# Layer norms whose inverse root takes a ScalarE square root and one refining round, and an output stored in two halves

## The edit

- The inverse root of each layer norm is made in another way: ScalarE takes the square root of var + eps (one instruction of one element a partition for each tile), VectorE takes its reciprocal, and one refining round of two steps follows. The integer guess and two of the three rounds are gone. A norm has seven VectorE steps (NORM_STEPS) in place of eleven. The step that makes -(var + eps)/2 stays, and stands between the statistics and the wait for ScalarE.
- The function that ScalarE needs for this (Sqrt) is first used in an instruction of its own, after the last evacuation of the attention and before the first norm; its result (first_root) is not read.
- A column with eps is set at the start by VectorE.
- y is stored by two DMA issues, one for each row tile, each after its own tile is ready, in place of one issue after both.

```diff
--- before.py
+++ after.py
@@ -107,8 +107,7 @@
 L_VALUE = L_ADD + SECOND_ALL
 LATE_COLS = L_VALUE + 2 * P

-RSQRT_MAGIC = float(0x5F3759DF - 2 ** 30 - 2 ** 22)
-NORM_STEPS = 4 + 2 * 3 + 1
+NORM_STEPS = 7
 QUANT_STEPS = 13

 
@@ -225,7 +224,8 @@
         wt_buf, we_buf, wr_buf, wd_buf = [sb(n, [P, P]) for n in ("wt_buf", "we_buf", "wr_buf", "wd_buf")]
         stats = sb("stats", [P, QT, 6])
         mv = sb("mv", [P, QT, 2])
-        rstd, neg_half_var, nt = [sb(n, [P, QT]) for n in ("rstd", "neg_half_var", "nt")]
+        rstd, neg_half_var, nt, root = [sb(n, [P, QT]) for n in ("rstd", "neg_half_var", "nt", "root")]
+        eps_col, first_root = [sb(n, [P, 1]) for n in ("eps_col", "first_root")]
         blkmax, blkscale, blkinv = [sb(n, [P, QT * NB]) for n in ("blkmax", "blkscale", "blkinv")]

         ps = ctx.enter_context(nc.psum_tensor("ps", [P, 8, CH], F32))
@@ -267,6 +267,7 @@
         partial_read, last_full = sem("partial_read"), sem("last_full")
         xd_ready, xd_turned, xdT_ready, ffn_full = sem("xd_ready"), sem("xd_turned"), sem("xdT_ready"), sem("ffn_full")
         y_ready, y_stored = sem("y_ready"), sem("y_stored")
+        eps_set, var_ready, root_ready = sem("eps_set"), sem("var_ready"), sem("root_ready")

         def bank(i):
             return ps[:, i, :]
@@ -380,10 +381,10 @@
                 for g in range(2):
                     load(g, t_parts, slice(0, 1), KS[:, TURNING:NP, :], t_loaded)

-                sp.wait_ge(y_ready, QT)
-                sp.dma_start(out.rearrange("(t p) d -> p t d", p=P),
-                             y[:].rearrange("p (t d) -> p t d", t=QT)).then_inc(y_stored, 16)
-                sp.wait_ge(y_stored, 16)
+                for t in range(QT):
+                    sp.wait_ge(y_ready, t + 1)
+                    sp.dma_start(out[t * P:(t + 1) * P, :], y[:, t * P:(t + 1) * P]).then_inc(y_stored, 16)
+                sp.wait_ge(y_stored, 16 * QT)

             @block.tensor
             def _(pe):
@@ -810,15 +811,26 @@
                     if i in SIDE:
                         side(*SIDE[i])
                 evacuate(NP - 1)
+                act.wait_ge(eps_set, 1)
+                act.activation(first_root[:], zeros[:, 0:1], ACT.Sqrt, bias=eps_col[:])
+
+                def roots(norm):
+                    for h in range(QT):
+                        act.wait_ge(var_ready, norm * QT + h + 1)
+                        act.activation(root[:, h:h + 1], mv[:, h, 1:2], ACT.Sqrt, bias=eps_col[:]).then_inc(root_ready, 1)
+
+                roots(0)
                 for t in range(QT):
                     act.wait_ge(xd_turned, t + 1)
                     act.copy(xdT[:, t * P:(t + 1) * P], bank(t)[:, 0:P]).then_inc(xdT_ready, 1)
+                roots(1)

             @block.vector
             def _(dve):
                 chain = Chain(dve, dve_step)
                 dve.memset(warm[:], 0.0).then_inc(warm_set, 1)
                 dve.memset(zeros[:], 0.0).then_inc(zeros_set, 1)
+                dve.memset(eps_col[:], EPS_LN).then_inc(eps_set, 1)
                 dve.memset(sel_sb[0:QUICK_ROWS.start], 0.0).then_inc(sel_zeroed, 1)

                 dve.wait_ge(w_first_loaded, 16)
@@ -941,31 +953,31 @@
                 def cut(ap, h):
                     return ap[:, h * P:(h + 1) * P]

-                def norm(k, src, dst, done):
+                def norm(k, number, src, dst, done):
                     for h in range(QT):
                         half = cut(src, h) if src is not None else bank(PVB + h)[:, 0:P]
                         if src is None and k == 0:
                             dve.wait_ge(ffn_full, h + 1)
-                        chain.need(done_at[h])
                         own = slice(h, h + 1)
                         neg_half, n, rs = [ap[:, own] for ap in (neg_half_var, nt, rstd)]
+                        chain.need(done_at[h])
                         if k == 0:
                             step(h, dve.bn_stats(stats[:, h, :], half))
                         elif k == 1:
-                            step(h, dve.bn_aggr(mv[:, h, :], stats[:, h, :]))
+                            dve.bn_aggr(mv[:, h, :], stats[:, h, :]).then_inc(var_ready, 1)
                         elif k == 2:
+                            dve.wait_ge(var_ready, number * QT + h + 1)
                             step(h, dve.tensor_scalar(neg_half, mv[:, own, 1], EPS_LN, -0.5, ALU.add, ALU.mult))
                         elif k == 3:
-
-                            step(h, dve.tensor_scalar(rs.bitcast(I32), neg_half.bitcast(I32), -0.5, RSQRT_MAGIC,
-                                                      ALU.mult, ALU.add))
-                        elif k == NORM_STEPS - 1:
+                            dve.wait_ge(root_ready, number * QT + h + 1)
+                            step(h, dve.reciprocal(rs, root[:, own]))
+                        elif k == 4:
+                            step(h, dve.scalar_tensor_tensor(n, rs, neg_half, rs, ALU.mult, ALU.mult))
+                        elif k == 5:
+                            step(h, dve.scalar_tensor_tensor(rs, n, 1.5, rs, ALU.add, ALU.mult))
+                        else:
                             dve.tensor_scalar(cut(dst, h), half, mv[:, h, 0:1], rs, ALU.subtract,
                                               ALU.mult).then_inc(done, 1)
-                        elif k % 2 == 0:
-                            step(h, dve.scalar_tensor_tensor(n, rs, neg_half, rs, ALU.mult, ALU.mult))
-                        else:
-                            step(h, dve.scalar_tensor_tensor(rs, n, 1.5, rs, ALU.add, ALU.mult))

                 dve.wait_ge(bias_added, 1)
                 for h in range(QT):
@@ -983,7 +995,7 @@
                         step(h, dve.scalar_tensor_tensor(cut(r1, h), bank(LAST_BANK[h])[:, g * P:(g + 1) * P],
                                                          last_inv[:, h, g:g + 1], cut(r1, h), ALU.mult, ALU.add))
                 for k in range(NORM_STEPS):
-                    norm(k, r1, x1, x1_ready)
+                    norm(k, 0, r1, x1, x1_ready)
                 for k in range(QUANT_STEPS):
                     for h in range(QT):
                         if k == 0:
@@ -992,7 +1004,7 @@
                                       h * NB, done_at[h])
                         done_at[h] = chain.k
                 for k in range(NORM_STEPS):
-                    norm(k, None, y, y_ready)
+                    norm(k, 1, None, y, y_ready)

             @block.gpsimd
             def _(pool):
```

## The computation

```python
def _layernorm(x, axis=-1, eps=1e-05):
    m = jnp.mean(x, axis=axis, keepdims=True)
    v = jnp.var(x, axis=axis, keepdims=True)
    return (x - m) / jnp.sqrt(v + eps)

# attention
attn = jnp.einsum('bhqd,bhkd->bhqk', query, key) / scale
attn = jax.nn.softmax(attn, axis=-1)
out = jnp.einsum('bhqk,bhkd->bhqd', attn, value)
out = out.transpose(0, 2, 1, 3).reshape(b, s, d_model)
return out @ Wo_w + Wo_b

# feed-forward: 6-bit values in blocks of 32 with a scale for each block
scales = jnp.maximum(jnp.max(jnp.abs(blocks), axis=-1) / FP6_E2M3_MAX, eps)
q = _nearest_on_grid(blocks / scales[..., None], _GRID)
out = xd @ wd.T + bias

# the whole
x = _layernorm(x + attention(x))
x = _layernorm(x + feed_forward(x))
```

## The kernel as it stood

| | |
|---|---|
| time, median of 3 runs (lowest to highest) | 135.83 us (135.8 to 136.48) |
| profiled execution: span of its slowest core | 135.3 us |
| spans of its eight cores | 132.6 to 135.3 us |
| mean granted TensorE clock of the cores | 0.984 to 0.992 |
| busy share of PE, DVE, ACT, POOL | 88%, 77%, 66%, 28% |
| instructions of DVE, ACT | 189, 174 |

### Its profile

The page is one execution under the profiler, slowest core; times in us unless marked ns, Lnnn a source line. Parts: engine busy times, 40 slices in busy tenths (PEclk is TensorE's granted clock), DMA queues, the critical chain, the costliest instruction groups (busy, mean ns, idle before and its releaser), DMA issues.

```text
span 135.3 us, 3114 instructions; the slowest of 8 cores (132.6 to 135.3 us)
## 1 busy us (share of the span) xinstructions
PE 119.3 (88%) x1162; PEld 49.7 (37%) x1162; DVE 103.7 (77%) x189; ACT 89.6 (66%) x174; POOL 37.3 (28%) x121
## 2 busy tenths in 40 slices
PE   7999996999789967996998999999999889899830
PEld 2364432547453313331332333333333232454420
DVE  3037777899999774796899989998995956169963
ACT  4034876552578895897899999899999788500010
POOL 7200000005360061387844304304505611002000
PEclk9999999999999999999999999999999999999996
DMA  4893333204899960000002300000000000000001
GB/s 116 116 324 86 112 107 111 73 18 99 189 136 137 103 148 29 0 2 5 0 12 51 108 8 5 0 0 5 2 0 5 0 0 5 0 0 0 2 0 39
DMA packets 4244, 7.28 MB, mean 54 GB/s; under 512 B 722, under 2 KB 2914, under 8 KB 4134
## 3 DMA queue, kind: packets, MB, share of 16 engines
q1 hardware_dynamic: 4230, 7.09, 24.7%
HBM read 5.65 MB, written 1.43 MB: 52 GB/s over the span
## 4 chain that ended last, share of the span: by engine, by line
PE 50%; DVE 26%; ACT 10%; issue 6%; POOL 5%; DVEq 0%; POOLq 0%
DVE pmax L852 15%; PE ps L592 12%; PE ps L575 8%; PE ps L544 7%; ACT probs L768 6%; PE ps L393 5%; PE ps L437 4%; PE ps L489 3%; PE ps L409 2%; PE ps L496 2%; POOL QS L1076 2%; ACT k_bf L733 1%; DVE nt L966 1%; DVE mrows L866 1%; PE ps L417 1%
## 5 line engine op out<-in xcount | busy, mean ns | idle before, releaser
L852 DVE TENSOR_REDUCE pmax<-ps 128x2 f32<-128x1024 f32 x64 | 74.8, 1213 | 9.8 <-PE ps L544 9.7
L768 ACT ACTIVATE probs<-ps 128x512 f32<-128x512 f32 x128 | 68.1, 605 | 7.6 <-PE ps L575 7.2
L592 PE MATMUL ps<-probs,VS 128*9 128x256 f32 x512 | 39.5, 381 | 3.6 <-ACT probs L768 1.8
L575 PE MATMUL ps<-QS,KS 51*128 51x256 bf16 x256 | 36.0, 272 | 2.3 <-DVE pmax L852 1.6
L544 PE MATMUL ps<-KS,QS 51*128 51x512 bf16 x128 | 34.0, 383 | 1.1 <-ACT KS L737 0.6
L575 PEld LDWEIGHTS ps<-QS,KS 51*128 51x128 bf16 x256 | 14.0, 94 | 30.4 <-DVE pmax L852 13.3
L1062 POOL TENSOR_TENSOR mparts<-negm,zeros 128x4 bf16<-128x4 f32 x8 | 1.7, 212 | 56.0 <-DVE negm L859 56.0
L1076 POOL COPY QS<-mrows 3x64 bf16<-3x64 bf16 x64 | 14.8, 232 | 7.0 <-DVE mrows L866 3.7
L393 PE MATMUL ps<-warm 128*128 128x512 bf16 x53 | 14.7, 442 | 1.0 <-DVE warm L820 1.0
L592 PEld LDWEIGHTS ps<-probs,VS 128*9 128x9 f32 x512 | 7.9, 88 | 17.2 <-ACT probs L768 10.6
L544 PEld LDWEIGHTS ps<-KS,QS 51*128 51x128 bf16 x128 | 9.9, 93 | 9.8 <-ACT KS L737 3.6
(11 more groups left out here) (126 smaller groups left out, 93.5 us busy)
## 6 DMA issues: line engine op xcount, KB each, us to landing
k_parts<-k_bf SPq DMA_DIRECT2D x8, 120.0 KB
late_sb<-w_late SPq DMA_DIRECT2D x1, 579.5 KB, 11.6
KS<-k_parts SPq DMA_DIRECT2D x6, 96.0 KB
KS<-k_parts SPq DMA_DIRECT2D x2, 288.0 KB
x_sb<-xT SPq DMA_DIRECT2D x2, 256.0 KB, 6.5
x_sb<-xT SPq DMA_DIRECT2D x1, 512.0 KB, 8.1
tab_sb<-tables SPq DMA_DIRECT2D x1, 512.0 KB, 13.4
KS<-k_parts SPq DMA_DIRECT2D x2, 192.0 KB
```

The costliest lines, as they stand in the source:

```text
L575: mm = pe.matmul(bank(b)[:, half * SQ:(half + 1) * SQ], KS[rows, unit, kb * P:(kb + 1) * P], QS[rows, unit, :], start=True, stop=True)
L592: mm = pe.matmul(ps[tile * QUAD:tile * QUAD + VW, PVB, 0:SQ], VS[:, 2 * pairs + half, 2 * unit + g, :], probs[:, j % PROBS, g, half * SQ:( ...
L768: act.activation(probs[:, j % PROBS, g, :], bank(b), ACT.Exp, scale=INV_TEMP).then_inc(ring_read, 1)
L852: dve.tensor_reduce(pmax[:, unit % 2, 2 * qt:2 * qt + 2, kc], ps[:, b:b + 2, :], AX.X, ALU.max).then_inc(r_used, 1)
```

## Forecast, written ahead of the run

The prediction took the tail's single chain of waits from the first norm on as the bound. Savings of 0.7 us in each norm and 0.1 us in the store sum to 1.5 us from 135.83: 134.4 us, range 133.8 to 135.3.

## Measured

New time over old: 0.9911, so faster.

The changed kernel takes 134.91 us (median of 13 runs) against 136.05 us for the kernel before (13 runs). The ratio is 0.9911, 95% interval 0.9886 to 0.9936, so it is faster by 0.9 to 1.6 us. The predicted time was 134.4 us, with a saving of 1.5 us from 135.83. Every median here counts all runs of its kernel, while the ratios leave out the few runs in a slower state (144.26 us for one run of the changed kernel; 136.4 us for one of the kernel with seven steps and no ScalarE; 572.97 us for the profiled run of the kernel with the roots alone, of which only cores 0 to 3 were undisturbed and are read).

A forecast was written before the change was run, and what follows sets the result against it.

The forecast's parts named there:

- A step taken out of a norm comes off the end.: In the tail from the first norm on, one chain of waits bounds the change, so removed norm steps shorten the end.
- A saving of 0.7 us in each norm: In each norm, variance step to writing step falls from 1.96 us to 1.1 to 1.3 us, saving about 0.7 us.
- allowance of 0.2 us for added waits: In each norm's new stretch, up to 0.2 us was added for extra waits.
- the way from the variance step to the root and from the root to the reciprocal: In each norm: first tile's variance there about 0.15 us after its start, plus some 0.1 us for two crossings.
- The round: The one refining round kept in each norm on VectorE: 0.45 us, from the spacing of the same pairs in old rounds.
- TensorE can take up at most 0.76 us in the first norm: TensorE's idle time ahead of the transposition caps the first norm's saving at 0.76 us; the second has no such bound.
- The table load fits into idle time, and no second one comes: The root's 1.28 us table load fits ScalarE's idle time after its last evacuation, around 118.5; a copy seems bound to no table.
- The strongest rival: On ScalarE, copies of xdT need another table than the root: two exposed loads, 1.28 us each, giving 136.9 us; chance 7%.
- The store: 0.1 us: At the end, the split store saves only the moving of half the bytes, 0 to 0.2 us of 1.9 us.
- The sum: Over both norms and the store: 0.7 + 0.7 + 0.1 = 1.5 us, about 1.1%, from 135.83 us.

## Afterwards

### Why the prediction was right

The main cause of the gain is that each layer norm lost steps from a chain in which VectorE waits for itself. The inverse root took 1.95 us from the start of the variance step to that of the writing step, and takes 1.31 us now. Two norms in a row make 1.28 us, and the second store issue adds 0.1: the tail from the last output projection to the end went from 16.76 to 15.34 us (middle of the eight cores), 1.42 us shorter. With the roots alone (the single store put back) the kernel took 134.66 us against 135.98, a ratio of 0.9897 (0.9873 to 0.9921), and with the split store alone 135.87, a ratio of 0.9971 (0.9948 to 0.9995).

- **"A step taken out of a norm comes off the end."** Right. In the changed kernel every other stretch of the tail up to the store kept its length to 0.02 us (6.72 to 6.74 us between the norms), so what left the norms left the end.
- **A saving of 0.7 us in each norm.** It was 0.64 us. The forecast gave 1.1 to 1.3 us for what is left of the stretch, the upper end with an allowance of 0.2 us for added waits, and 1.31 was measured. The allowance was used up by terms that were priced low: the root, 0.28 us in place of 0.206; the way from the variance step to the root and from the root to the reciprocal, 0.19 + 0.12 = 0.31 us in place of 0.25; and the reciprocal, 0.27 us to the next step in place of 0.19, as the second tile's reciprocal also needs its own root, which ends at 121.08, after the first reciprocal has begun at 121.00. The round took 0.44 us, as forecast (0.45). So the total came inside by the allowance and not by its terms. The root was priced by an exponential of four elements without a bias column; it has such a column. The Trainium skill (ScalarE: Activation LUTs, What ACT_TABLE_LOAD costs) gives about 280 ns for an activation with a column as bias, plus 0.83 ns an element, and 186 ns with immediates; the 279 to 295 ns of this trace agree with the first.
- **What the visit to ScalarE gives back.** The forecast had it inside that sum. Measured by itself, in the kernel before with one refining round in place of three, so seven steps on VectorE and no root on ScalarE, a norm takes 1.05 us (134.23 us for the kernel, ratio 0.9864). So the four steps fewer are worth 0.90 us, the visit costs 0.26 us of them, and 0.64 us remain. One step is cheap (0.19 to 0.26 us from it to the next, for one element a partition on both tiles), but four of them cost more than one round trip.
- **TensorE can take up at most 0.76 us in the first norm.** This step was wrong, without harm here: the change takes only 0.64 us out of the first norm. The idle time read before the transposition of xd was 0.76 us; with two refining rounds left out, 0.90 us came out of the first norm, and the transposition still began 0.34 us after the start of VectorE's last step on xd, as before. How much could be taken out before TensorE is waited for isn't known. The ends of pipelined matmuls in the trace are modelled, and the next one began 0.15 us before the end drawn for the last.
- **The table load fits into idle time, and no second one comes.** Right: the load, 1.28 us long and straight behind the last evacuation, ended 1.65 us before the first root starts, and the copies between the roots need none. The Trainium skill (ScalarE: Activation LUTs, Table sets: the hidden batching unit) says that copy is in every set; this trace agrees, with one load for roots and copies. It fits only because a square root is asked for early: without that instruction the load waits for the variance, the first norm takes 2.65 us in place of 1.31, and the kernel took 136.50 us, 0.4% slower than the one before. The longer norm accounts for the loss of the gain; the half microsecond by which this kernel is slower than the one before is explained only in part, by a granted clock that fell before the last product on two of eight cores. The strongest rival (a load at each change between copy and root, 136.9 us) fell, as no such load occurs.
- **The store: 0.1 us.** Right. The second half is issued 0.83 us after y's writing step begins, against 0.75 us for the whole, since each issue takes some 0.4 us and the second queues behind the first; from issue to landing it takes 1.6 us in place of 1.9. From the writing step to the end this leaves 2.85 us in place of 2.99.
- **The sum.** 1.5 us were forecast, the tail shows 1.42, and the times show 0.9 to 1.6 (ratio 0.9911, 0.9886 to 0.9936). The medians are 1.14 us apart; 1.42 lies within the interval, and the start of the tail varies between cores by over 1.6 us in either kernel, so that the difference of 0.3 us between trace and medians can't be given a cause. The absolute time was forecast 0.5 us low: the kernel before came out 0.22 us higher in more runs (136.05 in place of 135.83), and the medians show about 0.3 us less gain than lies between 135.83 and 134.4.

### What to carry to other kernels

In a tail where one engine works on small pieces and waits for its own result each time, count steps times the spacing from one step to the next (here 0.19 to 0.26 us for one element a partition on two tiles), not busy time; a visit to another engine is worth its price (0.26 us here) if the steps it removes cost more than that. Ask for the other engine's function once, early, in idle time: here the table load waited together with the instruction that needed it, and 1.34 us of the 1.42 us won hung on that one instruction. Splitting the final store gained only what the shorter landing gives (0.1 us), as the issues queued one behind the other.

### What the runs showed of the hardware

- A table load written nowhere in the kernel sits behind the semaphore wait of its activation: with the early square root left out, ScalarE was idle for 3.00 us and began the load at 120.96, after the variance step had begun at 120.72 and its first result was there. The delay was 1.34 us, for a load of 1.28 us.
- A square root of one element a partition with a bias column takes 279 to 295 ns, and an exponential of four elements without one 206 ns. The two differ in function too, and no run separates it from the column.
- With two refining rounds left out, the transposition of xd began at 126.47 while the product before it on TensorE was drawn to 126.62. The ends of matmuls are modelled in the profile, and here the idle time of 0.76 us read before the transposition was less than what could be taken out ahead of it: 0.90 us came out without a wait.
- The load for the square root stayed at its own 1.28 us in both places, exposed or not: the root followed at once, 0.01 to 0.02 us behind it (118.95 to 118.96, and 122.24 to 122.26).
- TensorE's granted clock can fall before its last products. With the early square root left out, TensorE was idle for 1.45 us before the transposition (0.76 us in the kernel before), and the product behind it took 0.90 us on one core and 0.74 us on another of eight, at a mean clock of 0.68 and 0.83, against 0.68 us at full clock on the rest. In the kernel before, this happened on no core; that the longer idle time is the reason is likely and not tested.
